# Turning the rows of a recurrence one step later, behind the next input products

### What is the reference?

```python
x = x + gnn0(layernorm(x), item_feat, adj, ...)      # relu(adj @ h + b), adj is 10000 x 10000
x = x + ffn0(layernorm(x)[None], W_ih, W_hh, ...)[0] # the LSTM below
x = x + gnn1(layernorm(x), adj, W)
x = x + ffn1(layernorm(x)[None], W_fx, ...)[0]       # slice weights, a mixer, a product back

x_proj = einsum('btd,gd->btg', x, W_ih) + b_ih + b_hh
def step(carry, xp):
    h, c = carry
    gates = xp + h @ W_hh.T
    i, f, g, o = split(gates, 4, axis=-1)
    c = sigmoid(f) * c + sigmoid(i) * tanh(g)
    h = sigmoid(o) * tanh(c)
    return ((h, c), h)
logits = einsum('bth,lh->btl', lstm_out, W_lin) + b_lin
g = argmax(logits, axis=-1)[..., None]
inc = cumsum(g * lstm_out, axis=1)
return 2.0 * lstm_out + (inc - g * lstm_out) * fw_att + (inc[:, -1:, :] - inc) * bw_att
```

### What does the change do?

In sweeps 0 and 1 group `e` is turned one step later than before, behind the input products of the next step, and VectorE normalises it in the step ahead of that, in three slots: one tile behind `keep`, one behind the cell, two behind the output. Two groups are turned ahead of sweep 0 in place of four, so 18 are turned inside the steps (7 in sweep 0, 11 in sweep 1). ScalarE copies a group in the step that turns it. The halving of gate weights and biases goes from VectorE, ahead of sweep 0, to ScalarE in group 1 of pass 1 (pieces 11 to 16 of it). The four memsets go from VectorE to GpSimd. ScalarE begins the LSTM with a Tanh of one column. The work on slice weights in sweep 1 moves to later steps, and its eight logit products are spread over four steps.

```diff
@@ -342,6 +342,15 @@
                                              bias=m["shift"][:, b:b + 1])
                 i.then_inc(rows_ready, 1)
 
+            def halve_gate_weights(k):
+                for weights, gain, lo, hi in ((m["w_ih"], 0.5, 0, 2), (m["w_ih"], 0.5, 3, 4), (m["w_hh"], 0.25, 0, 2),
+                                              (m["w_hh"], 0.25, 3, 4), (m["w_hh"], 0.5, 2, 3))[k:k + 1]:
+                    here = weights[:, lo * D:hi * D]
+                    nc.scalar.activation(here, here, ACT.Copy, scale=gain)
+                if k == 5:
+                    nc.scalar.activation(m["gate_b"][:, 0:2], m["gate_b"][:, 0:2], ACT.Copy, scale=0.5)
+                    nc.scalar.activation(m["gate_b"][:, 3:4], m["gate_b"][:, 3:4], ACT.Copy, scale=0.5)
+
             for g in range(GROUPS):
                 for k in range(CHUNKS_G):
                     n = g * CHUNKS_G + k
@@ -350,6 +359,8 @@
                         act.wait_ge(high_used, n - HIGHS + 1)
                         act.wait_ge(low_made, n - HIGHS + 1)
                     nc.scalar.activation(high[n % HIGHS][:], panel[n % slots][0:T, 0:SPLIT, :], ACT.Copy).then_inc(high_made, 1)
+                    if g == 1 and 11 <= k < 17:
+                        halve_gate_weights(k - 11)
                     if k == 0 and g > 0:
                         keep_sums(g - 1)
                     if k == BACK - 1 and g > 0:
@@ -579,6 +590,7 @@
 TOLERANCE = 1e-6
 LATE_GROUPS = WARM * CHUNKS // GT
 TURN_ORDER = tuple(range(GROUPS - LATE_GROUPS, GROUPS)) + tuple(range(GROUPS - LATE_GROUPS))
+AHEAD = 2
 I, F, G, O = range(4)
 ORDER = (F, I, G, O)
 
@@ -626,7 +638,7 @@
         bank = m["bank"]
         turning = bank[6:8]
         X_LESS, X_LAST, T_WIDE, LOGITS, BIAS, TEMPS, T_KEPT, W_LOGIT, FX_LESS, FX_LAST, FX_TURN, W_FX = (
-            9, 10, 11, 11, 12, 13, 14, 15, 16, 17, 18, 19)
+            11, 12, 13, 14, 18, 19, 20, 21, 22, 23, 25, 27)
         sums = [{F: bank[odd * 3][:, 0:CHUNKS], I: bank[odd * 3 + 1][:, 0:CHUNKS], G: bank[odd * 3 + 2][:, 0:CHUNKS],
                  O: bank[odd * 3][:, 256:256 + CHUNKS]} for odd in range(2)]
         logits = [bank[6 + odd][:, 0:CHUNKS] for odd in range(2)]
@@ -648,6 +660,16 @@
 
         def steps_before(s):
             return 0 if isinstance(s, int) and s == 0 else s * STEPS - (STEPS - WARM)
+
+        def turned_in(s, t):
+            return AHEAD - 1 + t - first_step(s) + (WARM if s == 1 else 0)
+
+        @block.gpsimd
+        def _(pool):
+            nc.gpsimd.memset(u_before(0), 0.0)
+            nc.gpsimd.memset(u_before(STEPS - WARM), 0.0)
+            nc.gpsimd.memset(cell_start[:], 0.0)
+            nc.gpsimd.memset(ones_col[:], 1.0).then_inc(prepared, 1)
 
         @block.sync
         def _(sp):
@@ -674,10 +696,11 @@
                 i.then_inc(rows_turned, 1)
 
             def slice_products(t):
-                if t == LOGITS:
-                    pe.wait_ge(rows_kept, GROUPS)
-                    pe.wait_ge(reduced, 3)
-                    for h in range(HEADS):
+                if LOGITS <= t < LOGITS + 4:
+                    if t == LOGITS:
+                        pe.wait_ge(rows_kept, GROUPS)
+                        pe.wait_ge(reduced, 3)
+                    for h in range((t - LOGITS) * 2, (t - LOGITS) * 2 + 2):
                         nc.tensor.matmul(bank[6][:, h * SL:(h + 1) * SL], x_raw[:, h, :], s_t[:],
                                          start=(h == 0), stop=False, skip_group_check=True)
                 if t == BIAS:
@@ -719,8 +742,8 @@
                     from_state(s, t, t % 2)
                     if t + 1 < STEPS:
                         from_input(t + 1, (t + 1) % 2)
-                    e = LATE_GROUPS + (t - first if s == 0 else WARM + t)
-                    if e < GROUPS:
+                    e = turned_in(s, t)
+                    if AHEAD <= e < GROUPS:
                         turn_rows(e)
                     if s == 1:
                         slice_products(t)
@@ -745,7 +768,7 @@
                 nc.tensor.matmul(tally[0:1, 0:2 * (CHUNKS - 1)], ones_col[:], near[:].rearrange("p a c -> p (a c)"),
                                  start=True, stop=True).then_inc(counted, 1)
 
-            for e in range(LATE_GROUPS):
+            for e in range(AHEAD):
                 turn_rows(e)
             pe.wait_ge(prepared, 1)
             opening_sweep(0)
@@ -788,11 +811,12 @@
                 first = first_step(s)
                 for t in range(first, STEPS):
                     step(steps_before(s) - first + t, t % 2)
-                    e = LATE_GROUPS + (t - first if s == 0 else WARM + t) - 1
-                    if LATE_GROUPS <= e < GROUPS:
+                    e = turned_in(s, t)
+                    if AHEAD <= e < GROUPS:
                         keep_rows(e)
 
-            for e in range(LATE_GROUPS):
+            nc.scalar.activation(gate[F][:, 0:1], m["gate_b"][:, F:F + 1], ACT.Tanh)
+            for e in range(AHEAD):
                 keep_rows(e)
             opening_sweep(0)
             opening_sweep(1)
@@ -811,14 +835,17 @@
         def _(dve):
             v = nc.vector
 
-            def normalise(e):
-                if e >= 2:
+            def normalise(e, tiles=range(GROUP)):
+                if e >= GROUPS:
+                    return
+                if e >= 2 and 0 in tiles:
                     dve.wait_ge(rows_turned, e - 1)
-                for q in range(GROUP):
+                for q in tiles:
                     b = TURN_ORDER[e] * GROUP + q
                     i = v.tensor_scalar(rows[e % 2][:, q, :], m["stream"][:, b, :], m["mean"][:, b:b + 1], m["rstd"][:, b:b + 1],
                                         ALU.subtract, ALU.mult)
-                i.then_inc(rows_made, 1)
+                if GROUP - 1 in tiles:
+                    i.then_inc(rows_made, 1)
 
             slice_link = chain(dve, slice_step)
 
@@ -857,18 +884,8 @@
                     dve.wait_ge(logit_made, 1)
                     v.tensor_copy(m["w_fx"][:], bank[7][:, :]).then_inc(fx_kept, 1)
 
-            for e in range(LATE_GROUPS):
+            for e in range(AHEAD):
                 normalise(e)
-            for w, gain in ((m["w_ih"], 0.5), (m["w_hh"], 0.25)):
-                v.tensor_scalar(w[:, 0:2 * D], w[:, 0:2 * D], gain, None, ALU.mult)
-                v.tensor_scalar(w[:, 3 * D:4 * D], w[:, 3 * D:4 * D], gain, None, ALU.mult)
-            v.tensor_scalar(m["w_hh"][:, 2 * D:3 * D], m["w_hh"][:, 2 * D:3 * D], 0.5, None, ALU.mult)
-            v.tensor_scalar(m["gate_b"][:, 0:2], m["gate_b"][:, 0:2], 0.5, None, ALU.mult)
-            v.tensor_scalar(m["gate_b"][:, 3:4], m["gate_b"][:, 3:4], 0.5, None, ALU.mult)
-            v.memset(u_before(0), 0.0)
-            v.memset(u_before(STEPS - WARM), 0.0)
-            v.memset(cell_start[:], 0.0)
-            v.memset(ones_col[:], 1.0).then_inc(prepared, 1)
             dve.wait_ge(prepared, 1)
 
             def gate_slot(s, t, odd):
@@ -891,12 +908,13 @@
                 v.scalar_tensor_tensor(slot(m["mixed_t"], t), run[odd][:], k_inc[:], part[odd][:], ALU.mult, ALU.add
                                        ).then_inc(mixed_made, 1)
 
-            def step(s, t, odd, gated, mixed):
+            def step(s, t, odd, gated, mixed, e=GROUPS):
                 n = steps_before(s) - first_step(s) + t
                 dve.wait_ge(gates_done, n * 4 + 1)
                 v.scalar_tensor_tensor(keep[:], gate[F][:], 1.0, cell[:], ALU.add, ALU.mult).then_inc(kept_done, 1)
                 if mixed:
                     part_slot(s, t - 2, odd)
+                normalise(e, (0,))
                 dve.wait_ge(gates_done, n * 4 + 3)
                 v.scalar_tensor_tensor(put[:], gate[I][:], 1.0, gate[G][:], ALU.add, ALU.mult).then_inc(put_done, 1)
                 dve.wait_ge(kept_done, n + 1)
@@ -904,8 +922,10 @@
                 v.scalar_tensor_tensor(cell[:], keep[:], 0.5, put[:], ALU.mult, ALU.add).then_inc(cell_done, 1)
                 if mixed:
                     mix_slot(s, t - 2, odd)
+                normalise(e, (1,))
                 dve.wait_ge(tanh_done, n + 1)
                 v.scalar_tensor_tensor(u_now(t), gate[O][:], 1.0, tc[:], ALU.add, ALU.mult).then_inc(u_done, 1)
+                normalise(e, (2, 3))
                 if gated:
                     if mixed:
                         dve.wait_ge(mixed_made, s * STEPS - 2 * STEPS + (t - 1))
@@ -917,10 +937,7 @@
                 dve.wait_ge(sweep_open, s + 1)
                 dve.sem_inc(u_done, 1)
                 for t in range(first, STEPS):
-                    step(s, t, t % 2, False, False)
-                    e = LATE_GROUPS + (t - first if s == 0 else WARM + t)
-                    if e < GROUPS:
-                        normalise(e)
+                    step(s, t, t % 2, False, False, turned_in(s, t) + 1)
                     if s == 1:
                         slice_weights(t)
```

### What does the profiler show before the change?

The page is one execution under the profiler, slowest core; times in us unless marked ns, Lnnn a source line. Parts: engine busy times, 40 slices in busy tenths (PEclk is TensorE's granted clock), DMA queues, the critical chain, the costliest instruction groups (busy, mean ns, idle before and its releaser), DMA issues. The chain is left out here.

```text
span 3346.8 us, 38965 instructions
## 1 busy us (share of the span) xinstructions
PE 3160.7 (94%) x12977; PEld 2279.0 (68%) x12977; DVE 2720.0 (81%) x3044; ACT 1626.9 (49%) x1826; POOL 729.0 (22%) x586
## 2 busy tenths in 40 slices
PE   6999999999999998799976899999999999989979
PEld 4666666666666665677765788887888878864459
DVE  6999999999999998444777788888888878878871
ACT  2333333333334333455531566766666666656630
POOL 1444444444444444000011000000000000004440
PEclk8999999999999999999985799999999999989979
DMA  7998998998988996000001599999999999973227
GB/s 295 321 318 322 333 324 313 331 326 313 332 325 310 335 325 226 1 1 0 0 1 49 203 366 364 378 365 366 374 371 376 361 358 369 366 262 123 101 99 259
DMA packets 146411, 883.41 MB, mean 264 GB/s; under 512 B 17353, under 2 KB 39241, under 8 KB 145354
## 3 DMA queue, kind: packets, MB, share of 16 engines
q1 hardware_dynamic: 143226, 875.07, 71.0%
q10 hardware_dynamic: 3024, 6.29, 0.5%
HBM read 855.57 MB, written 25.72 MB: 263 GB/s over the span
## 5 line engine op out<-in xcount | busy, mean ns | idle before, releaser
L543 DVE TENSOR_TENSOR low_b<-panel_b,high_b 125x2000 fp32r<-125x2000 f32 x400 | 894.9, 2241 | 192.4 <-ACT high_b L518 179.9
L518 ACT ACTIVATE high_b<-panel_b 125x2000 fp32r<-125x2000 f32 x400 | 751.9, 1880 | 356.9 <-DMA panel_b<-in_adj_t_dram 338.4
L290 PE MATMUL bank<-panel_a,item_whole 125*128 125x500 f32 x1600 | 739.0, 584 | 14.6 <-PEq L178 14.6
L352 ACT ACTIVATE high_a<-panel_a 125x1000 fp32r<-125x1000 f32 x400 | 411.1, 1036 | 551.9 <-PE bank L297 320.8
L426 DVE TENSOR_TENSOR bank<-bank,panel_a 125x1500 f32<-125x1500 f32 x380 | 652.8, 1718 | 0.0
L489 PE MATMUL bank<-high_b,feats_high 125*128 125x500 f32 x1600 | 625.5, 391 | 5.6 <-ACT high_b L518 5.4
L381 POOL TENSOR_TENSOR pool_sums_a<-pool_sums_a,panel_a 125x500 f32<-125x500 f32 x380 | 492.4, 1296 | 629.6 <-DVE low_a L416 624.1
L491 PE MATMUL bank<-high_b,feats_low 125*128 125x500 f32 x1600 | 622.2, 389 | 0.0
L416 DVE TENSOR_TENSOR low_a<-panel_a,high_a 125x1000 fp32r<-125x1000 f32 x400 | 510.3, 1276 | 69.2 <-ACT high_a L352 41.0
L295 PE MATMUL bank<-high_a,item_high 125*128 125x500 f32 x800 | 468.5, 586 | 0.0
L290 PEld LDWEIGHTS bank<-panel_a,item_whole 125*128 125x128 f32 x1600 | 298.6, 190 | 233.1 <-issue 208.3
(11 more groups left out here) (309 smaller groups left out, 2814.0 us busy)
## 6 DMA issues: line engine op xcount, KB each, us to landing
panel_a<-in_adj_t_dram SPq DMA_DIRECT2D x400, 1000.0 KB, 6.4
panel_b<-in_adj_t_dram SPq DMA_DIRECT2D x400, 1000.0 KB, 7.0
slice_weights_dram<-weight_t_o SPq DMA_DIRECT2D x80, 250.0 KB, 2.2
weight_o<-slice_weights_dram SPq DMA_DIRECT2D x20, 1000.0 KB, 7.9
out_dram<-stream ACTq DMA_DIRECT2D x20, 256.0 KB, 6.0
item_t<-in_item_t_dram SPq DMA_DIRECT2D x5, 1000.0 KB, 13.2
stream<-in_x_t_dram SPq DMA_DIRECT2D x4, 1024.0 KB, 28.0
w_in<-in_w_in_t_dram SPq DMA_DIRECT2D x1, 2336.0 KB
```

Of the source, the lines that this page charges most:

```text
L290: t = nc.tensor.matmul(sums_t, whole[:, k * WHOLE + q, :], panel[n % slots][0:T, SPLIT + q, :], start=(k == 0 and q == 0), stop=False, ski ...
L352: nc.scalar.activation(high[n % HIGHS][:], panel[n % slots][0:T, 0:SPLIT, :], ACT.Copy).then_inc(high_made, 1)
L518: nc.scalar.activation(high[n % HIGHS][:], panel[n % slots][0:T], ACT.Copy).then_inc(high_made, 1)
L543: nc.vector.tensor_tensor(low[n % LOWS][:], panel[n % slots][0:T], high[n % HIGHS][:].bitcast(F32), ALU.subtract).then_inc(low_made, 1)
```

### How long did it take before?

| what | before |
|---|---|
| median of 3 runs | 3328.09 us |
| range of the 3 runs | 3310.56 to 3331.68 us |
| profiled execution, its own time | 3348.61 us |
| span of that execution's trace | 3346.8 us |
| TensorE busy | 3160.7 us (94%) |
| VectorE busy | 2720.0 us (81%) |
| ScalarE busy | 1626.9 us (49%) |
| GpSimd busy | 729.0 us (22%) |
| pass 1, VectorE's subtraction and its sum, for each of 400 pieces | 1276 ns and 1718 ns |
| gate activation, mean of one | 469 ns |

### What was expected?

The prediction took the latency of one dependent loop through TensorE, ScalarE and VectorE as the bound, with no engine full. Its terms, -22.6 - 1.5 - 2 + 1.5 + 1, some 24 us, gave 3304 us, range 3291 to 3317.

### Faster or slower?

The kernel after took 3282.0 us (median of 4 runs, 3278.62 to 3294.26), the kernel before beside it 3329.89 us (median of 4 runs, 3310.56 to 3342.47).

What follows compares the result with a forecast made beforehand.

Steps and rivals of the forecast that it cites:

- each turned group costs 1.41 us: Steps that turn rows: transposes wait for VectorE's late rows ahead of the state products; 16 groups cost 22.6 us together.
- the place behind the input products is free: Recurrence steps: transposes put behind the input products, rows ready a step ahead, leave a step near 3.97 us.
- the witness for it: The step ending at 1479.67 us already turns four 128x128 blocks behind the input products and still takes 3.97 us.
- ScalarE's copy costs up to 0.1 us: Turning steps: the copy right behind the turned rows may push the first gate; about 1.5 us lost over 18 groups.
- splitting the logit products saves 1.5 us: Sweep 1: eight logit products over four steps remove the 5.49 us step, 1.5 us over the plain one.
- the start gains 2 us: LSTM start: first input products begin about 3 us earlier behind two groups; the slow clock may take 1 us back.
- the halvings in the first pass cost 1 us: First pass, which VectorE bounds: halvings moved to ScalarE, put at 1 us lost.
- the time before less the sum: Whole program: the terms sum to some 24 us gained, giving a predicted 3304 us.

### Why was the prediction wrong?

The main cause of the gain was named rightly, and it is the turning: a step that turns rows fell from 5.38 to 3.97 us. With this part alone the 16 turning steps, with the change of sweep among them, took 65.17 us in place of 87.76, 22.6 us less. In the whole change they took 64.82 us. Together with the other parts the stages that the diff touches became 28 us shorter in the traces. Taken from the 3328 us of before, this alone would have ended at 3300 us, inside the forecast range of 3291 to 3317.

What the measured 48 us have beyond that lies, in the profiled pair, in two stages that the diff does not touch. The feature stage, a loop of 20 groups ahead of the second pass over the matrix, took 52.2 us in place of 77.3, by TensorE's clock, and that second pass took 1098.5 us in place of 1114.8. Without these two stages the pair is 28.6 us apart. Runs with the same clock in the feature stage, six of the kernel after beside eleven of before, lie 29.1 us apart by means at the high clock, which leaves nothing for the second pass, and 34.8 us at the low one, from two runs after and five before.

Point by point, in the order of the forecast sum (22.6 and 1.5 and 2 us gained, 1.5 and 1 us lost, 24 in all):

- That each turned group costs 1.41 us because the transposes wait for VectorE, 22.6 us for 16, was right: 22.6 us for this part alone, 22.9 us in the whole change. In the whole change the steps give 21.2 us (15 x 1.41), and the change from sweep 0 to sweep 1, cell to cell, fell from 7.07 to 5.27 us, 1.8 in place of 1.41. That the part alone measured 22.6 to the tenth is chance: one of its steps took 0.35 us more than the others.
- That the place behind the input products is free for the transposes was right, and the witness for it, a later step that turned four blocks there, was a sound one.
- That ScalarE's copy costs up to 0.1 us in each of 18 groups, 1.5 us, was wrong. The copy ends 0.01 us before the first gate is due, and the step does not grow: it costs nothing.
- That splitting the logit products saves 1.5 us was mis-sized: 0.8 us. The one step of 5.49 us was replaced by four of 4.15 us, each 0.18 over the plain step: two products start 0.09 us later than four transposes did and take 0.07 us longer.
- That the start gains 2 us was mis-sized: 3.9 us. The first input products began 3.75 us earlier, and the clock did not take a part of that back: it rose during those products, which took 2.94 us in place of 3.66. No run changes the start alone; it took 12.3 to 13.6 us in three profiles with the old start and 8.1 to 8.9 in four with the new one.
- That the halvings in the first pass cost 1 us was wrong: nothing of it shows. The first normalised row of the LSTM came at 1332.0 to 1333.3 us with them there and at 1332.3 to 1333.2 us without.
- The forecast for the touched stages was thus 24 us against 28, and the sum has no term for the steps of sweep 2, which became 2.2 us shorter. The step that failed, and put the time outside the range, is the one that carried the rest of the program over unchanged: the time before less the sum. The time before, a median of three runs from 3310.56 to 3331.68 us, was taken as a fixed number, with a range of 13 us to either side of the forecast, though these runs lie 21 us apart and the profiled one 17 us above them, and nothing was asked of what spread them. The feature stage alone spreads runs by 25 us, and the profile of before showed it at half clock; the second pass took 1098 to 1117 us in seven profiles.

Could the change itself have set that clock? Fourteen products that nothing reads, put ahead of the features, brought the kernel before to 52.1 us in this stage, and with them in both kernels the difference was 28.3 us by means. The unchanged kernel after, run again, had the stage at 77.2 us in its profile. So the stage's length follows the clock in either kernel, and the change does not hold the clock high. Whether it shifts the odds of the two levels stays open: by the mean granted clock the feature stage was at the high level in 7 of 10 runs of the kernel after and in 15 of the 31 runs of the kernel before whose clock is on record, too few to tell. The clocks of the four runs of before behind the 48 us are not on record, so how the other 20 us divide between the stage and the second pass is not shown; the profiled pair has both, 25.1 and 16.3 us.

Of the parts of the change, the three slots on VectorE bring next to nothing: with all four tiles in one slot behind the output the step kept its 3.97 us, only the change of sweep grew by 0.5 us, and the two sweeps took 199.9 us in place of 199.7. What counts is the step of lead together with the place behind the input products; the two were not tried apart.

### What carries over to other kernels?

In a dependent loop, work that shares its engines belongs behind the products that can be issued early, with its inputs made a step ahead; then four transposes (0.59 us together) and a copy (0.59 us) cost nothing, up to the gap that the loop leaves on each engine (here VectorE had 0.77 us to spare, and ScalarE's copy fitted by 0.01 us). Before a time is forecast as old time less gain, look for stages of the old kernel that run at half clock: a stage that may come out at either level belongs in the range. When a measured gain is larger than the stages touched by the edit can give, compare the profiles stage by stage, and group the runs by granted clock before crediting the edit.

### What did the runs show of the hardware?

The feature stage runs at either clock for nearly all of its length. At 0.50 (1.2 GHz) it took 77.2 to 77.3 us in four profiles, with TensorE busy 58 us of it; at 0.93 to 1.00 (2.4 GHz) it took 52.1 to 52.2 us in three, with TensorE busy 33 or 34 us. In the kernel after, at 0.93, the clock was half for the first 4.6 and the last 3.2 us and full for the 44.4 us between. The clock had fallen in the mix stage ahead of it, where TensorE was busy 26.9 of 56.1 us at a mean granted clock of 0.52 and 0.53, in the kernel before and in the kernel after alike; what differs between the profiles is whether it rose again during the features. Two profiles of the same kernel, as timelines of TensorE at the same place, the first at the high clock, the second at the low one:

```profile
1774.67 1.14 PE L1158 MATMUL bank<-gnn_w,norm_t_f 128*125 128x128 f32 x8 [0.68 <-ACT norm_t_f L1179]
1775.65 0.59 PE L1150 MATMUL bank<-ident,rows_f 125*128 125x125 f32 x4
1777.00 1.14 PE L1158 MATMUL bank<-gnn_w,norm_t_f 128*125 128x128 f32 x8 [0.76 <-ACT norm_t_f L1179]
```

```profile
1775.96 2.07 PE L1158 MATMUL bank<-gnn_w,norm_t_f 128*125 128x128 f32 x8 [0.68 <-ACT norm_t_f L1179]
1777.82 1.04 PE L1150 MATMUL bank<-ident,rows_f 125*128 125x125 f32 x4
1779.62 2.06 PE L1158 MATMUL bank<-gnn_w,norm_t_f 128*125 128x128 f32 x8 [0.76 <-ACT norm_t_f L1179]
```

The waits for ScalarE are the same; the products and transposes take half the time, and one group goes by in 2.3 us in place of 3.7. TensorE is on the loop of this stage at either clock. A TensorE kept busy for some 14 us ahead of the stage, 14 products in three places, came with the high clock in all 14 runs.

The Trainium skill, "TensorE: Matmul & The Clock Gate", Part 1, says that the point at which the clock rises differs between runs of one kernel, and that the cost of the ramp is under 1% of a typical span. The runs agree with the first: in one profile of the kernel after the clock rose 4.6 us into the feature stage, in another not within its 77.2 us. The second is of the right size, since 25 us are 0.76% of 3282 us, but here it is a whole stage that stayed at half clock and not one ramp, and it is half of the difference that was to be explained.

The second pass over the matrix, the same instructions in every kernel, took 1098.3 to 1116.8 us in seven profiles, in no clear order by kernel: 1114.8 before, 1107.9 before with the added products, 1108.5 with the turning alone, 1098.5 and 1098.3 after, 1110.8 after with VectorE's four tiles in one slot, 1116.8 after with the added products. What sets it was not tried.
